# Third attention of a two-layer decoder: scores fed from DRAM quarter by quarter, first four tiles placed inside the norm's chain

**Trace summary.** The page is one execution under the profiler, slowest core; times in us unless marked ns, Lnnn a source line. Parts: engine busy times, 40 slices in busy tenths (PEclk is TensorE's granted clock), DMA queues, the critical chain, the costliest instruction groups (busy, mean ns, idle before and its releaser), DMA issues.

```text
span 351.1 us, 6536 instructions; the slowest of 8 cores (348.4 to 351.1 us)
## 1 busy us (share of the span) xinstructions
PE 332.1 (95%) x2418; PEld 250.9 (71%) x2418; DVE 243.0 (69%) x518; ACT 194.5 (55%) x373; POOL 170.0 (48%) x143
## 2 busy tenths in 40 slices
PE   6999999999999989998899999998999999999994
PEld 2665566555567888798787898876677777866993
DVE  3867687766722699778698988746677777724555
ACT  3584586545540167264189999466556665533320
POOL 2145867999695565210055412370455666662201
PEclk9899999999999999999999999999999999999998
DMA  7987001110010500000344100022022211200000
GB/s 184 263 245 273 22 19 25 30 30 20 22 33 23 208 33 3 2 0 17 77 90 121 37 22 2 1 51 50 17 52 49 51 43 41 52 3 0 3 0 15
DMA packets 18839, 19.55 MB, mean 56 GB/s; under 512 B 7851, under 2 KB 15480, under 8 KB 18296
## 3 DMA queue, kind: packets, MB, share of 16 engines
q1 hardware_dynamic: 18664, 19.01, 19.9%
q10 hardware_dynamic: 144, 0.13, 0.1%
HBM read 12.64 MB, written 1.18 MB: 39 GB/s over the span
## 4 chain that ended last, share of the span: by engine, by line
PE 76%; DVE 10%; DMA 4%; ACT 3%; POOL 3%; issue 3%; SPq 1%; DVEq 0%; POOLq 0%; ACTq 0%
PE ps L565 71%; POOL arena L427 2%; PE ps L1011 2%; PE ps L682 2%; DVE res L1761 2%; DMA arena<-wkA_dram 1%; PE ps L588 1%; DMA arena_r<-k_scratch 1%; DMA k_scratch<-arena 1%; DVE stats L1468 1%; DVE arena_r L1532 1%; ACT arena L1276 1%; ACT att_w L1357 1%; DVE veps L1476 1%; DVE mv L1471 1%
## 5 line engine op out<-in xcount | busy, mean ns | idle before, releaser
L565 PE MATMUL ps<-arena_r 64*128 64x512 f32 (+4 forms) x608 | 106.6, 368 | 3.1 <-DVE v_b L1663 0.6
L565 PEld LDWEIGHTS ps<-arena_r 64*128 64x128 f32 (+2 forms) x608 | 71.0, 185 | 26.4 <-issue 11.9
L1276 ACT ACTIVATE arena<-ps 128x1024 f32<-128x1024 f32 (+1 forms) x56 | 53.8, 964 | 39.0 <-PE ps L565 36.4
L427 POOL TENSOR_TENSOR arena<-arena 128x1024 f32<-128x1024 f32 x23 | 54.7, 2378 | 15.8 <-ACT arena L1276 13.6
L565 PE MATMUL ps<-wD_h,wqB_h 128*128 128x384 f32 (+1 forms) x240 | 54.3, 340 | 0.0
L1555 DVE TENSOR_REDUCE minus_max<-ps 128x1 f32<-128x512 f32 x64 | 39.3, 682 | 19.5 <-PE ps L565 19.4
L565 PE MATMUL ps<-arena 128*64 128x512 f32 (+2 forms) x288 | 50.3, 483 | 0.0
L1422 ACT ACTIVATE arena<-ps,negm 128x512 f32<-128x512 f32 x64 | 43.0, 715 | 1.4 <-DVE negm L1830 1.3
L565 PEld LDWEIGHTS ps<-wD_h,wqB_h 128*128 128x128 f32 (+1 forms) x240 | 41.5, 191 | 3.1 <-issue 0.2
L1830 DVE TENSOR_REDUCE negm<-ps 128x1 f32<-128x512 f32 x64 | 39.8, 681 | 4.2 <-PE ps L565 4.2
L565 PE MATMUL ps<-keyh,att_w 128*128 128x256 f32 (+2 forms) x128 | 34.4, 334 | 2.2 <-ACT att_w L1357 1.4
(11 more groups left out here) (218 smaller groups left out, 578.0 us busy)
## 6 DMA issues: line engine op xcount, KB each, us to landing
arena_r<-arena_r SPq DMA_DIRECT2D x16, 148.0 KB, 2.3
gate_up<-gate_up_dram SPq DMA_DIRECT2D x1, 2304.0 KB, 12.7
over_all<-over_sum SPq DMA_DIRECT2D x56, 32.0 KB, 1.9
downF<-downF_dram SPq DMA_DIRECT2D x1, 1152.0 KB, 15.0
arena_r<-q_scratch SPq DMA_DIRECT2D x4, 256.0 KB
arena_r<-k_scratch SPq DMA_DIRECT2D x8, 128.0 KB
arena_r<-arena_r SPq DMA_DIRECT2D x16, 64.0 KB, 2.1
arena<-wvA_dram SPq DMA_DIRECT2D x2, 256.0 KB, 5.9
```

The lines of the kernel that those rows point to most:

```text
L427: nc.gpsimd.tensor_tensor(acc[p % 2], first, pt[(TT * p + k) % SLOTS], ALU.add).then_inc(s["padd"], 1)
L565: return pe.matmul(out, lhsT, rhs, start=start, stop=stop, skip_group_check=True)
L1276: nc.scalar.activation(pt[i % SLOTS][0:n, 0:2 * width].rearrange("p (hh t) -> p hh t", hh=2), ps[0:n, bank:bank + 2, 0:width], ACT.Exp, sc ...
```

**Starting point.**

| what | value |
| --- | --- |
| median of 3 runs | 353.03 us (352.41 to 353.4) |
| profiled execution | 353.01 us, span of its slowest core (core 4) 351.1 us |
| the other cores | 348.4 to 349.9 us |
| PE busy | 332.1 us, 95% |
| VectorE busy | 243.0 us, 69% |
| ScalarE busy | 194.5 us, 55% |
| GpSimd busy | 170.0 us, 48% |
| granted TensorE clock of core 4 | 0.992 |
| 64 row maxima (L1830) | 39.8 us, 681 ns each |
| 64 exponentials (L1422) | 43.0 us, 715 ns each |
| weight load of a score tile on TensorE | 0.19 us, overlapping the matmul ahead of it |
| VectorE's last low part of token tiles 1 to 3 (L1809) ends | 177.23 us |

**Reference program.**

```python
x = _layernorm(x + _L0_attn_ref(x, ...))          # 16 heads of 64
x = _layernorm(x + _L0_xattn_ref(x, ctx, ctx, ...))
x = _layernorm(x + _L0_ffn_ref(x, ...))           # 8 experts, gelu: its norm is "c" in the kernel
x = _layernorm(x + _L1_attn_ref(x, ...))          # the third attention, below
x = _layernorm(x + _L1_xattn_ref(ctx, x, ...))
x = _layernorm(x + _L1_ffn_ref(x, ...))

def _L1_attn_ref(X_embed, W_q, b_q, W_k, b_k, W_v, b_v, W_o, b_o):   # X_embed (4, 512, 128)
    Q, K, V = X_embed @ W_q + b_q, X_embed @ W_k + b_k, X_embed @ W_v + b_v
    Q = (Q * scale).reshape(n, heads, l, d)       # heads = 16, d = 8: a plain reshape, so a
    K = (K * scale).reshape(n, heads, l, d)       # head is 32 tokens x 16 chunks of 8 columns
    V = V.reshape(n, heads, l, d)
    scores = jnp.einsum('neax,nebx->neab', Q, K)
    A = jax.nn.softmax(scores, axis=2)
    diag = jnp.diagonal(A, axis1=2, axis2=3)      # only the diagonal of A is used
    out = (diag[..., None] * V).reshape(n, l, hid)
    return out @ W_o + b_o
```

**Modification.** The columns of W_q and W_k are reordered on the host, so that partition 16x + c holds dimension x of chunk c; `chunk_ones` is reordered with them. Four scratch tensors, one for each quarter, hold q and k together. A quarter is stored in two transfers (high parts of q and k, low parts of q and k) and loaded in three (q's high parts, q's low parts, k whole, each with rows repeated); before, quarter 0 took four stores, the quarters 1 to 3 took four together, and each quarter three loads. Keys are written by token within a head, so a tile's keys are 128 consecutive values of a row read as `(n e)`, with a stride of four elements. The first four score tiles are issued before the transposes of token tiles 1 to 3, and VectorE and ScalarE have the steps of norm, transposes and split between these tiles. GpSimd makes the low parts of token tiles 1 to 3, and v is made after tile 6 instead of tile 1.

```diff
-        ks = [v.rearrange("p (e c t) -> p e c t", e=4, c=HEADS) for v in qk_parts[2:4]]
+        ks = [v.rearrange("p (n e) -> p e n", e=4) for v in qk_parts[2:4]]
...
+        qk_at = 8 * T + 8 * P + 9 * T
+        qk_all = arena[:, qk_at:qk_at + 4 * T].rearrange("p (j n t) -> p j n t", j=2, n=2)
...
+        qk_scratch = [nc.dram_tensor(f"qk_scratch{u}", [2, 2, DB, HEADS, P], F32, kind="Internal").ap() for u in range(TT)]
...
+        def by_token(keys):
+
+            return keys.rearrange("p (u t e) -> p u e t", e=4, t=TH)
...
 # sync engine
-            for i, part in enumerate((D_["hi"], D_["lo"])):
-                sp.wait_ge(part, 1)
-                sp.dma_start(q_scratch[0][i].rearrange("x u c t -> c x u t"), qk_hl[i][:, 0:P]).then_inc(D_["scratch0"], 16)
-            for i, part in enumerate((D_["hi"], D_["lo"])):
-                sp.wait_ge(part, 2)
-                sp.dma_start(k_scratch[0][i].rearrange("x u e c t -> c x (u e) t"), qk_hl[2 + i][:, 0:P]).then_inc(D_["scratch0"], 16)
-            sp.wait_ge(D_["zero"], 4)
-            sp.wait_ge(D_["scratch0"], 16 * 4)
-            for u in range(4):
-                if u == 1:
-                    sp.wait_ge(D_["hi"], 4)
-                    sp.wait_ge(D_["lo"], 4)
-                    for i in range(2):
-                        sp.dma_start(q_scratch[1][i].rearrange("x u c t -> c x u t"), qk_hl[i][:, P:T]).then_inc(D_["scratch1"], 16)
-                        sp.dma_start(k_scratch[1][i].rearrange("x u e c t -> c x (u e) t"), qk_hl[2 + i][:, P:T]
-                                     ).then_inc(D_["scratch1"], 16)
-                    sp.wait_ge(D_["scratch1"], 16 * 4)
-                if u >= 2:
-                    sp.wait_ge(D_["score"], 16 * (u - 1))
-                part, at = min(u, 1), max(u - 1, 0)
-                src = q_scratch[part][:, :, at].rearrange("n x c t -> (n x) (c t)")[:, None].to_broadcast([2 * DB, 2, QW])
-                sp.dma_start(qk_parts[u % 2][0:4 * DB].bitcast(F32), src).then_inc(D_[f"qk{u}"], 16)
-                for n in range(2):
-                    src = k_scratch[part][:, :, at].rearrange("n x e c t -> x n (e c t)")
-                    sp.dma_start(qk_parts[2 + u % 2][2 * DB * n:2 * DB * n + 2 * DB].bitcast(F32), src).then_inc(D_[f"qk{u}"], 16)
+            def keep_qk(u, i, signal):
+
+                sp.dma_start(qk_scratch[u][:, i].rearrange("j x c t -> (x c) j t"), qk_all[:, :, i, quarter(u)]).then_inc(signal, 16)
+
+            def load_qk(u):
+
+                k_rows = qk_scratch[u][1].rearrange("n x c t -> (n x) (c t)")
+                for i in range(2):
+                    src = qk_scratch[u][0, i].rearrange("x c t -> x (c t)")[None].to_broadcast([2, DB, QW])
+                    sp.dma_start(qk_parts[u % 2][2 * DB * i:2 * DB * i + 2 * DB].bitcast(F32), src).then_inc(D_[f"qk{u}"], 16)
+                sp.dma_start(qk_parts[2 + u % 2][0:4 * DB].bitcast(F32), k_rows[None].to_broadcast([2, 2 * DB, QW])
+                             ).then_inc(D_[f"qk{u}"], 16)
+
+            for u in range(2):
+                for i, part in enumerate((D_["hi"], D_["lo"])):
+                    sp.wait_ge(part, 2 * u + 2)
+                    keep_qk(u, i, D_[f"scratch{u}"])
+                if u == 0:
+                    sp.wait_ge(D_["zero"], 4)
+                sp.wait_ge(D_[f"scratch{u}"], 16 * 2)
+                load_qk(u)
+            for u in range(2, TT):
+                for i in range(2):
+                    keep_qk(u, i, D_["scratch2"])
+            sp.wait_ge(D_["scratch2"], 16 * 4)
+            for u in range(2, TT):
+                sp.wait_ge(D_["score"], 16 * (u - 1))
+                load_qk(u)
...
 # GpSimd
-            pool.wait_ge(D_["qk32"], 4)
+            for j in range(2):
+                pool.wait_ge(D_["hi"], 3 + j)
+                nc.gpsimd.tensor_tensor(qk_hl[2 * j + 1][:, LATER].bitcast(F32R), (qd, kd)[j][:, LATER], qk_hl[2 * j][:, LATER],
+                                        ALU.subtract).then_inc(D_["lo"], 1)
             pool.wait_ge(D_["v"], 1)
-            nc.gpsimd.tensor_tensor(own_qk, qd, kd, ALU.mult).then_inc(D_["qk"], 1)
+            nc.gpsimd.tensor_tensor(own_qk.rearrange("p (u e t) -> p u e t", e=4, t=TH), qd.rearrange("p (u e t) -> p u e t", e=4, t=TH),
+                                    by_token(kd), ALU.mult).then_inc(D_["qk"], 1)
...
 # TensorE, diagonal_attention
-                stay_warm(16, 0)
-                transpose_group("c", 1, x0)
-                stay_warm(3, 0)
-                project_c(1)
-                mm3(ps[:, 7, :], cols(split_w["wD"], slice(2 * P, 3 * P)), (xh, xl)).then_inc(s["qkv"], 1)
-                stay_warm(8, 0)
-                for n in range(TILES):
+
+                def tile(n):
+
                     e, i = divmod(n, 4)
                     u = e // 4
                     if n % 16 == 0:
-                        pe.wait_ge(s[f"qk{u}"], 48)
+                        pe.wait_ge(s[f"qk{u}"], 16 * 3)
                     if n >= 4:
                         pe.wait_ge(s["prob"], n - 3)
-                    mm(ps[:, n % 4, :], ks[u % 2][:, e % 4, 4 * i:4 * i + 4, :].rearrange("p c t -> p (c t)"),
+                    mm(ps[:, n % 4, :], ks[u % 2][:, e % 4, P * i:P * i + P],
                        qs[u % 2][:, :, TH * (e % 4):TH * (e % 4) + TH]).then_inc(s["score"], 1)
+
+                stay_warm(2, 6)
+                pe.wait_ge(C_["acc"], EXP + 2)
+                for n in range(4):
+                    tile(n)
+                stay_warm(6, 6)
+                transpose_group("c", 1, x0)
+                stay_warm(3, 7)
+                project_c(1)
+                mm3(ps[:, 7, :], cols(split_w["wD"], slice(2 * P, 3 * P)), (xh, xl)).then_inc(s["qkv"], 1)
+                for n in range(TILES):
+                    if n >= 4:
+                        tile(n)
                     if n in OWN_AT:
                         own_scores(OWN_AT.index(n))
                     elif n in SPREAD_AT:
                         spread_sums(SPREAD_AT.index(n))
                     elif n == TILES - 3:
                         diagonal_projection(0)
-                    else:
+                    elif n >= 4:
                         stay_warm(2, 6)
...
 # ScalarE
-            transposed_hi("c", 1)
-            qk_hi(1)
             for n in range(TILES):
+                if n == 1:
+                    transposed_hi("c", 1)
+                if n == 3:
+                    qk_hi(1)
...
 # VectorE
-                    v.tensor_scalar(dst[:, token_cols(GROUPS["c"][i])], ps[:, bank, out], bD[:, j:j + 1], P ** -0.5, ALU.add, ALU.mult
-                                    ).then_inc(D_["qk32"], 1)
+                    dst, src = dst[:, token_cols(GROUPS["c"][i])], ps[:, bank, out]
+                    if j == 1:
+                        dst, src = by_token(dst), src.rearrange("p (u e t) -> p u e t", e=4, t=TH)
+                    v.tensor_scalar(dst, src, bD[:, j:j + 1], P ** -0.5, ALU.add, ALU.mult).then_inc(D_["qk32"], 1)
...
-                apply_norm("c", res, x0, GROUPS["c"][1:], done=1)
-                transposed_lo("c", 1)
-                scaled_qk(1)
-                qk_lo(1)
                 for n in range(TILES):
+                    if n == 1:
+                        apply_norm("c", res, x0, GROUPS["c"][1:], done=1)
+                    if n == 2:
+                        transposed_lo("c", 1)
+                    if n == 3:
+                        scaled_qk(1)
                     dve.wait_ge(s["score"], n + 1)
                     v.tensor_reduce(negm[:, n:n + 1], ps[:, n % 4, :], AX, ALU.max, negate=True).then_inc(s["negmax"], 1)
-                    if n == 1:
+                    if n == 6:
```

More of the change, by code:

```diff
@@ L235, in build @@
         C_ = sems("C", "route gin gexp up act down acc")
-        D_ = sems("D", "resid zero qkv qk32 hi lo scratch0 scratch1 qk0 qk1 qk2 qk3 score negmax prob qk rn rn_last own num ev rec v r r_last spread ov proj")
+        D_ = sems("D", "resid zero qkv qk32 hi lo scratch0 scratch1 scratch2 qk0 qk1 qk2 qk3 score negmax prob qk rn rn_last own num ev rec v r r_last spread ov proj")
         F_ = sems("F", "w_hi w_lo x32 route up silu h down acc")
@@ L1943 @@
     part, col = np.arange(P), np.arange(P)
+    by_dim = part % HEADS * DB + part // HEADS
     spread = np.zeros((P, 4, P), f32)
@@ L1947 @@
     arrays = {
-        "ident": np.eye(P, dtype=f32), "spread": spread, "chunk_ones": (part[:, None] // DB == part[None, :] // DB).astype(f32),
+        "ident": np.eye(P, dtype=f32), "spread": spread, "chunk_ones": (part[:, None] % HEADS == part[None, :] // DB).astype(f32),
         "tok_eye": (part[:, None] % TH == np.arange(TH)[None, :]).astype(f32),
@@ L1961 @@
         "rC": x["L0_ffn_router_w"].T, "rF": x["L1_ffn_router"].T,
-        "wD": cat([x["L1_attn_W_q"], x["L1_attn_W_k"], x["L1_attn_W_v"]], axis=1), "woD": x["L1_attn_W_o"],
-        "bD": np.stack([x["L1_attn_b_q"], x["L1_attn_b_k"], x["L1_attn_b_v"]], axis=1),
```

(2 more changed lines are left out.)

**Forecast.** ScalarE's exponentials, one every 0.66 us, pace the third attention's 64 tiles; starting three tiles earlier gains 2.0 us, quarter 1 lets through about half. The sum, 1.1 us off 353.03, gives 351.9 us, range 350.4 to 353.7.

**Effect.** The edit cost 6.0% of the run time.

The changed kernel takes 374.05 us (median of 4, 372.97 to 374.93) against 352.84 us of the kernel before (median of 4): ratio 1.0599, 95% interval 1.0565 to 1.0632. That is 21.2 us more, on all cores alike: their spans are 369.1 to 372.0 us in the profiled execution.

What follows compares the result with a forecast made beforehand.

Steps and rivals of the forecast that it cites:

- Quarter 0 lands near 172.1, quarter 1 at 187.5: Third attention's loads: two stores instead of four land quarter 0 near 172.1, quarter 1 at 187.5, passing about half the gain.
- Tile 0's maximum holds the norm by 1.6 us: Chain ahead of the score tiles: tile 0's matmul and maximum hold the norm until about 173.3 instead of 171.71.
- Three tiles of gain, 2.0 us: Start of the third attention's tiles: exponential 3 starts near 178.4, where exponential 0 stood, a gain of 2.0 us.
- If the stride doubles the weight load, 0.1 us a tile and 358 us: Score tiles on PE: doubled 0.19 us weight loads put PE 0.1 us behind ScalarE in 60 tiles; slower overall had 0.16.
- GpSimd's weight splits start a microsecond later: Own scores after tile 20 wait behind GpSimd's 7.08 us splits, about a microsecond later, holding the gain to about half.

**Why the prediction was wrong.**

**The main cause.** The change writes each load of a quarter with a repeat of two in its outer dimension, and such a load keeps two of the 16 DMA engines busy: their mean share is 0.12 to 0.14 at 49 to 57 GB/s, with two packets in flight, where the kernel before had 0.67 at 175 GB/s for the same 512 KB. The last load of a quarter lands 11.75 us after its issue instead of 4.32. With only the loads written as before, rows outermost, the changed kernel took 357.73 us instead of 374.05: 16.3 of the 21.2 us. That holds what the early tiles add to a slow load; with the first four tiles behind the chain of norm, transposes and projection, the same step is worth 7.9 us (363.75 to 355.82). The other way round, the kernel before with only the loads in the new form took 365.3 us instead of 352.9, 12.4 us more.

**"Quarter 0 lands near 172.1, quarter 1 at 187.5": wrong, and this is the step that failed.** The prediction counted bytes, transfers and the length of a store's runs (two stores instead of four) and took the loads as equal, since each quarter still had three of the same total size. It did not look at how the rows of a load are spread. On the core whose statistics begin at 167.0, quarter 0 let tile 0 start at 178.1 and quarter 1 let tile 16 start at 202.75. The stores did get faster, 1.8 to 1.9 us instead of 3.5 to 3.7 where nothing stood ahead of them; that was right, and far too small to matter. Of those of quarters 2 and 3, behind the slow loads of quarter 1, the last took 11.12 us. With the loads written as before, quarter 0 still let tile 0 start 4.3 us after the statistics began (171.34 against 167.02), not 2.6: the prediction's 172.1 stands beside 169.50 on core 4, which began last of the eight cores (the others at 166.3 to 168.0).

**"Tile 0's maximum holds the norm by 1.6 us": the mechanism was right, the size was not.** The change has VectorE take tile 0's maximum before it applies the norm, so the norm waits for quarter 0, and so it did. From the statistics to the norm there were 2.2 us before (169.50 to 171.71), and 12.6 us after (167.00 to 179.56): a slip of 10.4 us instead of 1.6. Everything behind it, quarter 1 included, slipped with it, so the two long transfers stood one after the other. With the first tiles put back behind the chain and the loads left slow, the kernel took 363.75 us, 10.3 us less. Even with the loads written as before the slip was 3.6 us (norm applied at 172.78, statistics at 167.02): tile 0 could not start before 171.34, and after the 5 us of waiting TensorE's granted clock had fallen to 0.50 (1.2 GHz), so the four tiles took their 2.06 us at half clock. In the kernel before TensorE ran 16 fillers at this place and kept 1.00; the change leaves 2 of them.

**"Three tiles of gain, 2.0 us": wrong.** With the loads written as before and the key weights read as neighbours (such a kernel multiplies other keys than it should, with the same sizes and waits), the kernels with early and late tiles took 355.0 and 356.2 us at the slowest core, and 351.85 and 351.3 us by the median span of the cores. The sign isn't settled, and a gain of 2 us would show in both. The prediction had exponential 3 where exponential 0 stood. On core 5 exponential 0 stood 9.03 us behind the start of the statistics before (166.82 to 175.85), and exponential 3 of that kernel with early tiles stood 12.56 us behind it (168.25 to 180.81). That is 3.5 us late, more than the 2.0 us that the three tiles bring. By this reading the early tiles pay for themselves only if their operands are there when the norm is ready; no run had them there in time.

**"If the stride doubles the weight load, 0.1 us a tile and 358 us": named, and partly real.** The load went from 188 to 310 ns, a factor of 1.65 and not 2 (both at full clock), and a tile with its fillers from 0.59 to 0.645 us on TensorE: still under ScalarE's 0.66. It costs nonetheless, as TensorE also does blocks of about 1 us for the own scores and sums between tiles and has to catch up behind each: tiles 16 to 63 took 38.11 us with the stride and 35.50 without, and the kernel 357.7 against 355.0 us, or 4.8 and 2.6 over the kernel before of the same series. So about 2.3 us of the loss, not 5. The 35.50 us hold 1.4 us at half clock, so on that core the stride is worth more, about 4 us. With late tiles the step shows at the median core (2.0 us) and not at the slowest, where one execution stands against six. The Trainium skill, Advanced Engine Details and Errata, section Memory Cachelines, says that SBUF has lines of 16 bytes and that access which goes to another line each time is penalized; four 4-byte values are such a line, and the 310 ns against 188 agree with it.

**"GpSimd's weight splits start a microsecond later": right in kind, too small.** With the loads as before, neighbouring weights and late tiles they began at 182.25 instead of 178.45 on the same core, 3.8 us later (0.6 of it because the stage began later there), mostly because v now comes after tile 6: GpSimd was idle for 4.66 us until v was there. TensorE waited 1.85 us for the own scores' row behind them. Yet that row was reached only 0.3 us later after the statistics than before, as the kernel before waited 1.43 us for quarter 1 four tiles earlier and this one didn't. After loads and stride 2.6 us remain with early tiles and 3.8 us with late ones. A part of them is TensorE's clock: in the profiled executions it fell to 0.50 behind the wait for quarter 0 on all eight cores with early tiles, and on four cores with late ones, among them the slowest, while it stayed at 1.00 on all eight in the kernel before. Of the late kernel's 3.8 us, 1.1 are left on the cores that kept a granted clock of 0.998 or more (350.4 against 349.3 us). No run tried to keep the clock up or moved v back, so how the rest divides is read from traces and stays open.

**The sum.** Each kernel is taken against the kernel before of its own series: the change 21.2 us over it, 4.8 with the loads written as before, 2.6 with the neighbouring weights as well. So loads 16.4 us, stride 2.3 us, rest 2.6 us, in this order of steps (the single 16.3 above is a difference across two series). The forecast of 351.9 us, range 350.4 to 353.7, with 0.16 for slower, left out the first of these, held the second for an unlikely way to lose, and took the third for a limit to a gain instead of a loss.

**What to carry to other kernels.**

Before a transfer is rewritten, read its outer dimension as well as its bytes: a repeat belongs inside the rows, and the DMA share of the window in which it runs (0.12 against 0.67 here) tells how many engines carry it: two of 16 are 0.125. Work put ahead of a chain needs its operands there first; otherwise, as here, the chain waits for the transfer, and the next transfer waits for the chain. Strided weights can cost even where TensorE seems to have slack (0.645 us a tile against 0.66), since that slack is what it catches up with. When only the slowest core of a kernel got worse, look at the granted clock of each core before looking for a wait.

**What the runs showed that was not expected.**

Behind the slow loads of quarter 1 the changed kernel issued four stores of 128 KB, and the last took 11.12 us from issue to landing, though from 196 to 202 the DMA engines were busy at 0.12 to 0.15. The single packets of the trace show why. Of the 1024 packets of 512 bytes that make up these stores, 929 had run by 196.04; then only the loads' 8 KB packets ran, and the last 95 came from 202.73 to 203.87, two or three at a time, when the loads were done. By that number they are the parts on the same two engines, which stood behind the loads, and the stores have landed only when the last part has. In the kernel before with the slow loads, the last store of quarter 1 likewise took 5.32 us instead of 3.67. And the slow loads took TensorE's clock with them: 1.0 to about 171, 0.50 (1.2 GHz) in the windows from 171 on, with no matmul since 166.3, and 0.60 on average from 178 to 182. The wait need not be that long: with the loads written as before TensorE stood still for 5.04 us and the clock was at 0.50 from 170 to 176 all the same.
